# A transformer layer on one core: loops written out, the output projection between K and Q, the last pair's ending spread over FFN groups

## The chip, the cores and the metric

The kernel runs on one core of a Trainium2 chip. The metric is the device time of one execution in microseconds (us); a smaller number is better. Three runs of the kernel before gave 1424.41, 1427.33 and 1428.32 us.

## The reference, cut to what matters

Four sequences of 1024 tokens with 128 features go through attention with 16 heads of 64, a layer norm with gamma and beta, a residual and a second layer norm, then a gated FFN of 384 with a residual and a last layer norm. All is float32.

```
q, k, v = split_heads(x @ w_q), split_heads(x @ w_k), split_heads(x @ w_v)
attn = softmax(einsum('bnqd,bnkd->bnqk', q, k) * 64 ** -0.5)
o = merge_heads(einsum('bnqk,bnkd->bnqd', attn, v))
y = layernorm(o @ w_proj + b_proj + x, 1e-6) * gamma + beta
x = layernorm(x + y, 1e-5)
h = silu(x @ wg.T) * (x @ wu.T)          # weights are int32 / 127
out = layernorm(x + h @ wd.T, 1e-5)
```

## The kernel before

**Pairs.** Attention is cut into 32 pairs: a pair is two heads of one sequence, so there are 8 pairs a sequence. A pair `p` on PE is `pair` (line 876 ff.). It does work for three pairs at once. For pair `n = p + 1` it projects K (`project`, L743, 6 matmuls), Q (`project_q`, L743, 6 matmuls) and V (`project_values`, L750) from x and weights that are split into a high and a low float16 part; for pair `r = p - 2` it projects the output (`project_o`, L849); for pair `p` it makes 16 score tiles. Before each score tile stands a "couple" for pair `n`: `max_tiles` (L790) computes the scores again at float16 precision in the other orientation, so that DVE can reduce them to the maximum of each row (`tile_max`, L1022).

**A score tile** (`score`, L810 and L815) is 8 matmuls that run two at a time: k_hi q_hi, k_lo q_hi, k_hi q_lo, and ones times the negative row maximum. ACT takes the exp of it into `probs` (L598), a ring of 8 slots. `VISITS` says when the probabilities are multiplied with V (`weigh`, L830): eight tiles behind step 8, eight behind step 15. PSUM is full: score tiles, K, O, V and the spread sum take turns in two slots (`RING_USERS`, `ring_free`), and the couples take turns in two others, of which one holds the bank `o_ps` that `weigh` writes. So the first `weigh` of a run waits for `row_max`, DVE's reduction of the last couple that lay in that bank (couple 7 for run 1), and `project_q` writes `side`, which overlaps both couples.

**Sums.** POOL adds the probability tiles up (L486), 14 adds a pair. ACT and DVE split the sum in two float16 parts (`split_sum`, L614 and L1044), PE spreads it over the partitions (`spread_sum`, L841) behind step 8, ACT keeps it (L620), it goes through DRAM for a cheap reciprocal (SP's queue and `invert`, L1039), comes back as `row_inv`, and DVE multiplies it to the output (`norm_o`, L1053). `project_o` and DVE's `add_y` (L1058) follow.

**Order.** Each engine's program is written by hand, in order, with semaphores. `over_pairs` writes out pairs 0, 1 and 2 and the last pair 31, and runs pairs 3 to 30 in a loop of 14 iterations with two pairs each; there the waits compare semaphores with register values. `Pair` computes those values. On DVE the order in a pair is `part_k`, `part_q`, `add_y`, the 16 reductions with the two sum splits behind reduction 8, `join_max`, `norm_o`.

**The ending.** The FFN runs over 8 groups of 512 tokens (`over_groups`, also with a loop in its middle). For a group PE turns x1 (`turn`, L935), computes gate and up in three blocks (`gate_up`, L946) and down (`down`, L955); ACT does silu (L691), DVE `hidden` (L1187) and the statistics of three layer norms (L1151, L1158) and `second_apply` (L1177), POOL `rstd_of` (L502 to L512) and `add_x` (L520, L523), ACT applies the first and third norm (L669). Group g works on norms of groups g+1 and g+2 ahead. The last pair has no pair after it: DVE and POOL share its adds (one head each), and its sum, reciprocal, norm, projection and addition stand in the groups 0 and 1 with functions of their own (`norm_end`, `project_end`, `add_end`), which work in eight parts.

Of the kernel before, what the change touches and what calls it, by code (L numbers as in the profile page):

```python
# [16 lines left out]
def attention_ffn_program(nc, x, w_q, w_k, w_v, w_proj, b_proj, ln_gamma, ln_beta, w_gate, w_up, w_down, out):  # L17
# [23 lines left out]
    KT = S // 128  # L41
# [15 lines left out]
    with ExitStack() as ctx:  # L57
# [79 lines left out]

        gate_ps = bank[0:2 * HB:2]
# [52 lines left out]
        end_inverted = sem("end_inverted")  # L191
# [3 lines left out]
        end_normed = sem("end_normed")  # L195
        end_projected = sem("end_projected")
        end_added = sem("end_added")
# [115 lines left out]
        def over_pairs(eng, pair, last_pair):  # L313

            for k in range(3):
                pair(Pair(eng, k // 2, k % 2), k, False)
            with eng.Fori(1, (PAIRS - 2) // 2) as i:  # L320
                kept = {}
                for off in (1, 2):
                    this = Pair(eng, i, off)
                    this.kept = kept
                    pair(this, 2, False)
            last_pair(Pair(eng, LAST // 2, LAST % 2))

        def over_groups(eng, step):

            def alone(number):
                step(Pair(eng, 0, number), lambda k: 0 <= number + k < GROUPS)

            alone(0)
            alone(1)
            with eng.Fori(1, GROUPS // 2 - 1) as i:
                kept = {}
                for off in range(2):  # L340
                    g = Pair(eng, i, off)
                    g.kept = kept
                    step(g, lambda k: True)
            for number in range(GROUPS - 2, GROUPS + 1):
                alone(number)
# [86 lines left out]

# [11 lines left out]
        def _(pool):  # L444
# [820 lines left out]
```

## Time and profile before

| what | value |
|---|---|
| median of 3 runs | 1427.33 us |
| profiled execution | 1425.68 us |
| its span | 1423.9 us |
| PE busy | 1347.4 us (95%) |
| POOL busy | 1197.6 us (84%) |
| DVE busy | 1088.2 us (76%) |
| ACT busy | 813.4 us (57%) |

The span is what the profiler saw between the first and the last instruction; the execution around it is 1.78 us longer. Busy shares are means over the whole span. PE's matmuls overlap in the record, so two matmuls that start together and last 0.38 us can follow each other every 0.22 us; starts are the better reading.

### The profile page before, as it was taken

What the parts mean: (1) busy time and instruction counts of PE and PEld (TensorE: products, weight loads), DVE (VectorE), ACT (ScalarE), POOL (GpSimd) and SP (SyncE); (2) the same over time, 40 slices, a digit from 0 to 9 for tenths busy, and PEclk for the clock granted to TensorE, in tenths of its full rate; (3) what the DMA queues carried; (4) which work ended last, traced back from release to release, by engine and by line L of the source; (5) the groups of instructions that cost most, each with busy time, mean ns of one, the idle gap of its engine ahead of it and who ended that gap; (6) DMA issues with size and microseconds to landing.
All of it is one profiled execution on the core that took longest, in us unless ns stands there. A gap on an engine that the chain in (4) does not pass through costs nothing.

```text
span 1423.9 us, 26705 instructions
## 1 busy us (share of the span) xinstructions
PE 1347.4 (95%) x9481; PEld 575.9 (40%) x9481; DVE 1088.2 (76%) x1063; ACT 813.4 (57%) x911; POOL 1197.6 (84%) x566
## 2 busy tenths in 40 slices
PE   4899999999999999999999999999999999997796
PEld 2334444334444444434444444433444444432454
DVE  5677777788878777778877877778887877777774
ACT  3366555666556655566655655565665565555354
POOL 5389989988888888988888888998888888898463
PEclk9899999999999999999999999999999999999799
DMA  4000000010000000010000000100000000000001
GB/s 145 7 9 24 24 24 24 23 35 17 8 22 23 23 23 23 23 37 15 9 21 22 23 23 23 37 23 23 15 8 22 23 23 23 17 17 18 0 23 38
DMA packets 43214, 34.13 MB, mean 24 GB/s; under 512 B 20784, under 2 KB 38320, under 8 KB 43184
## 3 DMA queue, kind: packets, MB, share of 16 engines
q1 hardware_dynamic: 41376, 31.39, 8.0%
q10 hardware_dynamic: 1808, 2.36, 0.5%
q8 instruction: 16, 0.26, 0.1%
q14 instruction: 14, 0.11, 0.0%
HBM read 22.81 MB, written 2.35 MB: 18 GB/s over the span
## 4 chain that ended last, share of the span: by engine, by line
PE 66%; DVE 16%; issue 10%; ACT 5%; POOL 2%; DMA 1%; DVEq 0%; ACTq 0%; POOLq 0%; SPq 0%
PE ps L810 23%; PE ps L830 17%; PE ps L815 7%; DVE sum_split L1044 7%; PE ps L790 7%; PE ps L743 5%; DVE y_tok L1058 3%; PE ps L841 2%; PE ps L849 2%; ACT sum_split L614 2%; DVE k_lo L1017 1%; ACT k_hi L569 1%; DVE tile_max L1022 1%; DVE q_lo L1011 1%; PE ps L955 1%
## 5 line engine op out<-in xcount | busy, mean ns | idle before, releaser
L486 POOL TENSOR_TENSOR prob_sum<-prob_sum,probs 128x1024 f32<-128x1024 f32 (+1 forms) x384 | 973.0, 2534 | 33.3 <-POOL prob_sum L486 0.5
L1022 DVE TENSOR_REDUCE tile_max<-ps 128x2 f32<-128x1024 f32 x512 | 591.0, 1215 | 64.8 <-PE ps L790 61.2
L598 ACT ACTIVATE probs<-ps 128x1024 f32<-128x1024 f32 x512 | 522.7, 1023 | 62.4 <-PE ps L815 29.8
L830 PE MATMUL ps<-probs,v_slot 128*64 128x512 f32 x2048 | 455.2, 595 | 0.0
L830 PEld LDWEIGHTS ps<-probs,v_slot 128*64 128x64 f32 x2048 | 153.9, 137 | 263.0 <-issue 224.7
L486 POOL TENSOR_TENSOR prob_sum<-probs 128x1024 f32<-128x1024 f32 (+1 forms) x64 | 149.5, 2335 | 116.6 <-ACT probs L598 116.5
L1044 DVE TENSOR_TENSOR sum_split<-prob_sum,sum_split 128x1024 f16<-128x1024 f32 x64 | 196.4, 3107 | 18.4 <-ACT sum_split L614 18.2
L790 PE MATMUL ps<-k_hi,q_hi 64*128 64x512 f16 x1024 | 197.5, 383 | 11.6 <-DVE tile_max L1022 11.4
L810 PE MATMUL ps<-q_hi,k_hi 64*128 64x512 f16 x1024 | 196.6, 381 | 5.6 <-ACT probs L598 2.3
L810 PE MATMUL ps<-q_hi,k_lo 64*128 64x512 f16 x1024 | 194.2, 376 | 0.0
L810 PE MATMUL ps<-q_lo,k_hi 64*128 64x512 f16 x1024 | 194.2, 376 | 0.0
L815 PE MATMUL ps<-m_tile,ones 64*128 64x512 f16 x1024 | 194.2, 376 | 0.0
L605 ACT ACTIVATE o_raw<-ps 128x512 f32<-128x512 f32 x64 | 38.2, 597 | 268.8 <-PE ps L830 268.8
L1053 DVE TENSOR_TENSOR o_norm<-o_raw,row_inv 128x1024 f32<-128x1024 f32 x31 | 83.6, 2696 | 81.4 <-DMA row_inv<-inv_dram 81.4
L1017 DVE SCALAR_TENSOR_TENSOR k_lo<-ps,k_hi 128x1024 f16<-128x1024 f32 x32 | 39.2, 1225 | 107.9 <-ACT k_hi L569 107.9
L810 PEld LDWEIGHTS ps<-q_hi,k_hi 64*128 64x128 f16 x1024 | 49.3, 93 | 166.9 <-ACT probs L598 141.5
L743 PE MATMUL ps<-x_slot,w_slot 128*128 128x512 f16 x372 | 85.9, 380 | 0.3 <-ACT wd_t L638 0.3
L790 PEld LDWEIGHTS ps<-k_hi,q_hi 64*128 64x128 f16 x1024 | 49.7, 94 | 86.7 <-DVE tile_max L1022 18.9
L815 PEld LDWEIGHTS ps<-m_tile,ones 64*128 64x128 f16 x1024 | 49.8, 94 | 60.7
L810 PEld LDWEIGHTS ps<-q_lo,k_hi 64*128 64x128 f16 x1024 | 49.8, 94 | 60.6
L575 ACT ACTIVATE v_slot<-ps 128x1024 f32<-128x1024 f32 x32 | 32.8, 1024 | 67.0 <-PE ps L750 67.0
L849 PE MATMUL ps<-wp_slot,o_norm 128*128 128x128 f32 x496 | 62.3, 280 | 4.9 <-DVE o_norm L1053 4.9
(92 smaller groups left out, 952.2 us busy)
## 6 DMA issues: line engine op xcount, KB each, us to landing
row_inv<-inv_dram SPq DMA_DIRECT2D x62, 256.0 KB, 3.8
w_slot<-w_split SPq DMA_DIRECT2D x31, 192.0 KB, 2.2
x_tok<-in_L_attn_x_dram SPq DMA_DIRECT2D x4, 512.0 KB, 13.6
x_slot<-x_split SPq DMA_DIRECT2D x4, 512.0 KB, 2.9
wp_slot<-in_L_attn_w_proj_dram SPq DMA_DIRECT2D x32, 64.0 KB, 2.1
out_dram<-x_split SPq DMA_DIRECT2D x8, 256.0 KB, 2.3
m_tile<-max_rows SPq DMA_DIRECT2D x64, 2.0 KB
sum_t<-row_sum SPq DMA_DIRECT2D x62, 4.0 KB, 2.0
```

The costliest lines, as they stand in the source:

```text
L486: pool.tensor_tensor(tot, a, probs[:, kt, heads, :], ALU.add).then_inc(summed, 1)
L598: act.activation(probs[:, step % KT, :, :], ring_of(f"S{step}").rearrange("p (h n) -> p h n", h=2), ACT.Exp).then_inc(exped, 1)
L743: mm = pe.matmul(dst[:, c * 512:(c + 1) * 512], w[:, wp, :], x_hl[:, xp, c * 512:(c + 1) * 512], start=t == 0, stop=t == 2)
L790: mm = pe.matmul(couple_of(m)[:, h * 512:(h + 1) * 512], q_hi[n.parity][ROWS[h], qt * 128:(qt + 1) * 128], k_hi[n.parity][ROWS[h], half * ...
L810: pe.matmul(dst[:, h * 512:(h + 1) * 512], k[s][ROWS[h], keys], q[s][ROWS[h], queries], start=t == 0, stop=False)
L815: mm = pe.matmul(dst[:, h * 512:(h + 1) * 512], ones[ROWS[h], :], m_tile[s][ROWS[h], queries], start=False, stop=True)
L830: mm = pe.matmul(o_ps[ROWS[h], :], v_slot[p.parity][:, kt, ROWS[h]], probs[:, kt, h, :], start=kt == 0, stop=kt == KT - 1)
L849: mm = pe.matmul(dst[:, t * D:(t + 1) * D], o_norm[:, t * 128:(t + 1) * 128], wp_slot[q.parity][:, :], start=True, stop=True)
L1017: dve.scalar_tensor_tensor(out=k_lo[n.parity][:, :], in0=src, scalar=1 / W_SCALE, in1=k_hi[n.parity][:, :], op0=ALU.mult, op1=ALU.subtract ...
L1022: dve.tensor_reduce(tile_max[:, m // 2::KT, m % 2], couple_of(m).rearrange("p (h n) -> p h n", h=2), AX_X, ALU.max).then_inc(row_max, 1)
L1044: dve.tensor_tensor(sum_split[:, 1, c, :, :], prob_sum[q.parity][:, c, :, :], sum_split[:, 0, c, :, :], ALU.subtract).then_inc(sum_low, 1)
L1053: dve.tensor_tensor(o_norm[:, :], o_raw[r.parity][:, :], row_inv[:, :], ALU.mult).then_inc(o_normed, 1)
```

## The change

- `over_pairs` and `over_groups` write out everything: 31 pairs and the last one, 9 group steps. No loop and no register value is left in them.
- On PE `project_o(r)` moves between the projection of K and that of Q; on DVE `add_y(r)` moves between `part_k` and `part_q`.
- On PE the couples of steps 0 to 8 stand behind the score tile of their step; those of steps 9 to 15 stay ahead of it.
- The last pair's sum goes the way of all other pairs (`split_sum`, `spread_sum`, `keep_sum`, `invert`, DRAM, `norm_o`, `project_o`, `add_y`), with its steps in groups 1 to 4; `norm_end`, `project_end` and `add_end` go. It uses the banks `late` of the third gate and up blocks, so PE waits in groups 2 and 4 for all of `hidden` of the group before.
- In the last pair the first norms of groups 0 and 1 stand earlier on DVE, POOL and ACT; the `turn` of group 0 goes ahead of `project_o` of pair 30.
- x1 has three buffers instead of two, and in a group DVE does `second_apply` of the next group ahead of `add_x1` of the previous one. silu, hidden and x1 lie in other tiles.

```diff
@@ tiles of the FFN
-        sil = stage[:, 0:HB * GROUP]
-        h_buf = [stage[:, (1 + s) * HB * GROUP:(2 + s) * HB * GROUP] for s in range(2)]
-        x1_buf = [a[0][:, :].bitcast(F32) for a in (q_hi, q_lo)]
-        x1_t = [a[0][:, :].bitcast(F32) for a in (k_hi, k_lo)]
+        sil = [sil_a[:, 0:GROUP], sil_a[:, GROUP:2 * GROUP], sil_b[:, 0:GROUP]]
+        h_buf = [h_all[:, s * HB * GROUP:(s + 1) * HB * GROUP] for s in range(2)]
+        x1_buf = [a[0][:, :].bitcast(F32) for a in (q_hi, q_lo, k_lo)]
+        x1_t = [a[0][:, :].bitcast(F32) for a in (k_hi, m_tile)]
+        late = ps[:, 4 * 512:6 * 512]
@@ over_pairs
-            for k in range(3):
-                pair(Pair(eng, k // 2, k % 2), k, False)
-            with eng.Fori(1, (PAIRS - 2) // 2) as i:
-                ...
-            last_pair(Pair(eng, LAST // 2, LAST % 2))
+            for number in range(LAST):
+                pair(Pair(eng, 0, number), min(number, 2), False)
+            last_pair(Pair(eng, 0, LAST))
@@ over_groups
-            alone(0)
-            alone(1)
-            with eng.Fori(1, GROUPS // 2 - 1) as i:
-                ...
-            for number in range(GROUPS - 2, GROUPS + 1):
-                alone(number)
+            for number in range(GROUPS + 1):
+                def has(k, number=number):
+                    return 0 <= number + k < GROUPS
+                step(Pair(eng, 0, number), has)
@@ SP, behind the pairs
             fetch_wp(LAST)
+            fetch_sums(LAST)
+            spread_inverse(LAST)
@@ POOL, last pair
+                if last:
+                    rstd_of(g0, 0, True)
 ...
+                        if last and done == 1:
+                            rstd_of(g1, 0, True)
                         if last and done == 7:
-                            rstd_of(g0, 0, True)
+                            add_x(g0)
                         if last and done == 8:
-                            add_x(g0)
-                        if last and done == 11:
+                            add_x(g1)
+                        if last and done == 10:
                             rstd_of(g0, 1, False)
-                            rstd_of(g1, 0, True)
                 if last:
-                    add_x(g1)
+                    rstd_of(g1, 1, False)
@@ ACT, last pair and groups
+                    if step == 8 and last:
+                        first_norm(Pair(act, 0, 0))
+                        first_norm(Pair(act, 0, 1))
                     if step == 8:
                         keep_o(p, 0, behind < 2)
-                    if step == 11 and last:
-                        first_norm(Pair(act, 0, 0))
+                if last:
+                    turn_kept(Pair(act, 0, 0))
                 keep_o(p, 1, False)
 ...
                 if has(0):
                     silu(g, 0)
+                if g.number == 1:
+                    split_sum(end, 0, True)
+                    split_sum(end, 1, True)
+                if g.number == 2:
+                    keep_sum(end, late, False)
@@ PE, pair
                     project(w_slot[n.parity], x_slot, 1, ring_of("K"), k_proj)
-                    project_q(n)
                 if behind == 2:
                     ring_free(p, "O", absent)
                     project_o(r, ring_of("O"))
                 if not last:
+                    project_q(n)
                     ring_free(p, "V", absent)
                     project_values(w_slot[n.parity], x_slot, ring_of("V"))
                 for step in range(STEPS):
-                    if not last:
+                    if not last and step > KT:
                         max_tiles(n, step)
                     score(p, step, absent)
+                    if not last and step <= KT:
+                        max_tiles(n, step)
@@ PE, groups
+                if g.number == 2:
+                    pe.wait_ge(h_ready, g.times(HB))
+                    spread_sum(end, late)
+                if g.number == 4:
+                    pe.wait_ge(h_ready, g.times(HB))
+                    project_o(end, late)
                 if has(-1):
                     down(g.step(-1))
 ...
                 if g.number == 0:
+                    pe.wait_ge(o_kept, 2 * PAIRS)
+                    pe.wait_ge(y_added, LAST)
+                if g.number == 2:
                     pe.wait_ge(sum_kept, PAIRS)
+                if g.number == 4:
+                    pe.wait_ge(y_added, PAIRS)
                 if has(0):
                     gate_up(g, 2)
-            turn(Pair(pe, 0, 0))
+            over_pairs(pe, pair, lambda p: pair(p, 2, True))
+            turn(Pair(pe, 0, 0))
+            project_o(end.step(-1), side)
@@ DVE, pair, last pair and groups
                 part_k(n, ring_of("K"))
-                part_q(n)
                 if behind == 2:
                     add_y(r, ring_of("O"))
+                part_q(n)
 ...
                 add_y(r, ring_of("O"))
+                dve.wait_ge(y_added, PAIRS - PB)
+                first_norm(g0)
+                first_norm(g1)
 ...
+                        if done == 7:
+                            second_stats(g0)
+                        if done == 10:
                             invert(q)
+                            second_stats(g1)
                         if done == 12:
                             second_apply(g0)
-                norm_o(q)
-                add_y(q, side)
+                        if done == 13:
+                            norm_o(q)
 ...
-                if has(1):
+                if has(1) and g.number != 0:
                     second_stats(g.step(1))
-                if has(2):
+                if has(2) and g.number != 4:
                     first_norm(g.step(2))
                 if has(0):
                     hidden(g, 0)
                 if g.number == 0:
+                    add_y(end.step(-1), side)
+                if g.number == 4:
+                    add_y(end, late)
+                    dve.wait_ge(y_added, PAIRS)
+                    first_norm(g.step(2))
+                if has(1):
+                    second_apply(g.step(1))
                 if has(-1):
                     add_x1(g.step(-1))
 ...
                 if g.number == 1:
-                    dve.wait_ge(end_added, 2)
+                    split_sum(end, 0)
+                    split_sum(end, 1)
+                if g.number == 2:
+                    invert(end)
+                if g.number == 3:
+                    norm_o(end)
```

## Rows read from the trace of the kernel before

**Rows 1.** The page: busy time of an engine (share of the span), and an instruction queue.
```profile
PE 1347.4 (95%) x9481; PEld 575.9 (40%) x9481; DVE 1088.2 (76%) x1063; ACT 813.4 (57%) x911; POOL 1197.6 (84%) x566
...
q8 instruction: 16, 0.26, 0.1%
```
**Rows 2.** Timeline of PE, written-out pair 2: start, us, engine, line, what, count.
```profile
123.46 2.76 PE L743 MATMUL ps<-x_slot,w_slot 128*128 128x512 f16 x12
126.06 1.95 PE L849 MATMUL ps<-wp_slot,o_norm 128*128 128x128 f32 x16
127.85 1.50 PE L750 MATMUL ps<-w_slot,x_slot 128*128 128x128 f16 x24
129.28 0.39 PE L790 MATMUL ps<-k_hi,q_hi 64*128 64x512 f16 x2
129.73 0.39 PE L810 MATMUL ps<-q_hi,k_hi 64*128 64x512 f16 x2
...
139.34 7.09 PE L830 MATMUL ps<-probs,v_slot 128*64 128x512 f32 x32
146.25 1.03 PE L841 MATMUL ps<-sum_split,ones 128*64 128x512 f16 x8
...
161.95 2.76 PE L743 MATMUL ps<-x_slot,w_slot 128*128 128x512 f16 x12
```
**Rows 3.** Timeline of PE, a loop pair that starts at 559.43, and the last pair's start.
```profile
567.65 0.38 PE L790 MATMUL ps<-k_hi,q_hi 64*128 64x512 f16 x2
568.01 0.39 PE L810 MATMUL ps<-q_hi,k_hi 64*128 64x512 f16 x2
...
575.91 7.09 PE L830 MATMUL ps<-probs,v_slot 128*64 128x512 f32 x32
583.36 1.05 PE L841 MATMUL ps<-sum_split,ones 128*64 128x512 f16 x8 [0.36 <-DVE sum_split L1044]
...
1274.91 2.05 PE L849 MATMUL ps<-wp_slot,o_norm 128*128 128x128 f32 x16
```
**Rows 4.** Timeline of DVE, pair 2.
```profile
127.32 1.23 DVE L1011 SCALAR_TENSOR_TENSOR q_lo<-ps,q_hi 128x1024 f16<-128x1024 f32 x1
...
129.72 10.46 DVE L1022 TENSOR_REDUCE tile_max<-ps 128x2 f32<-128x1024 f32 x9
140.37 4.53 DVE L1044 TENSOR_TENSOR sum_split<-prob_sum,sum_split 128x1024 f16<-128x1024 f32 x2 [0.20 <-ACT sum_split L614]
```
**Rows 5.** Timeline of DVE, the loop pair.
```profile
576.87 6.34 DVE L1044 TENSOR_TENSOR sum_split<-prob_sum,sum_split 128x1024 f16<-128x1024 f32 x2 [0.58 <-ACT sum_split L614]
```
**Rows 6.** Timeline of ACT, pair 2.
```profile
126.26 1.02 ACT L563 ACTIVATE q_hi<-ps 128x1024 f16<-128x1024 f32 x1 [0.27 <-PE ps L743]
129.39 1.02 ACT L575 ACTIVATE v_slot<-ps 128x1024 f32<-128x1024 f32 x1 [2.10 <-PE ps L750]
```
**Rows 7.** Timeline of POOL, pair 2, then the loop pair.
```profile
132.99 2.35 POOL L486 TENSOR_TENSOR prob_sum<-probs 128x1024 f32<-128x1024 f32 x1 [1.28 <-ACT probs L598]
135.49 16.60 POOL L486 TENSOR_TENSOR prob_sum<-prob_sum,probs 128x1024 f32<-128x1024 f32 x6
...
571.60 16.25 POOL L486 TENSOR_TENSOR prob_sum<-prob_sum,probs 128x1024 f32<-128x1024 f32 x6
```
**Rows 8.** Timeline of PE, the ending: project_o of pair 30, gate_up of groups 0, 2, 7.
```profile
1316.60 3.78 PE L849 MATMUL ps<-wp_slot,o_norm 128*128 128x128 f32 x16 [4.91 <-DVE o_norm L1053]
...
1321.92 2.07 PE L946 MATMUL ps<-k_hi,wg_t 128*128 128x512 f32 x2 [0.69 <-ACT k_hi L685]
...
1355.58 1.02 PE L946 MATMUL ps<-k_hi,wg_t 128*128 128x512 f32 x2
...
1403.01 1.02 PE L946 MATMUL ps<-k_lo,wg_t 128*128 128x512 f32 x2
```
**Rows 9.** Busy time by stretch: length, PE, PEld, DVE, ACT, POOL, granted clock, DMA.
```profile
1355.50:1403.00 47.50, 42.59 (x201) 26.04 (x200) 34.80 (x152) 25.49 (x56) 29.69 (x55) 1.00 0.10 28
```
**Rows 10.** Timeline of DVE, last pair: second_apply of group 0.
```profile
1310.79 1.13 DVE L1177 TENSOR_SCALAR q_hi<-x_split,mean_var,rstd 128x128 f32<-128x128 f32 x4 [2.43 <-POOL rstd L507]
```
**Rows 11.** Timeline of ACT, last pair: first_norm of group 0.
```profile
1300.13 1.63 ACT L669 ACTIVATE x_split<-y_tok,shift,rstd 128x128 f32<-128x128 f32 x4
```

More of the change, by code:

```diff
@@ L690, in silu @@
                     act.wait_ge(h_ready, g.times(HB, j + 1 - HB))
-                act.activation(sil[:, j * GROUP:(j + 1) * GROUP], gate_ps[j], ACT.Silu).then_inc(silu_done, 1)
+                act.activation(sil[j], gate_ps[j], ACT.Silu).then_inc(silu_done, 1)
             def group(g, has):
@@ L708, in _ @@
             end = Pair(act, LAST // 2, LAST % 2)
-            turn_kept(Pair(act, 0, 0))
-            first_norm(Pair(act, 0, 1))
-            split_sum(end, 0, True)
-            split_sum(end, 1, True)
-            keep_sum(end, side, False)
             over_groups(act, group)
@@ L913, in pair @@
                         spread_sum(q, ring_of("SPREAD"))
-                if last:
-                    project_o(q, side)
-            over_pairs(pe, pair, lambda p: pair(p, 2, True))
             end = Pair(pe, LAST // 2, LAST % 2)
-            def project_end(half):
-                for t in range(KT // 2):
-                    part = half * (KT // 2) + t
-                    pe.wait_ge(end_normed, part + 1)
-                    mm = pe.matmul(down_ps[:, t * D:(t + 1) * D], o_norm[:, part * 128:(part + 1) * 128],
-                                   wp_slot[end.parity][:, :], start=True, stop=True)
-                mm.then_inc(end_projected, 1)
             def turn(g):
@@ L1171, in second_apply @@
                 dve.wait_ge(rstd_done[1], g.times(1, 1))
-                if not g.early:
-                    dve.wait_ge(x1_turned, g.times(1, -1))
-                    dve.wait_ge(r2_ready, g.times(1, -1))
+                if g.number >= 3:
+                    dve.wait_ge(x1_turned, g.times(1, -2))
+                    dve.wait_ge(r2_ready, g.times(1, -2))
                 for t in range(GT):
                     cols = slice(t * D, (t + 1) * D)
-                    last = dve.tensor_scalar(x1_buf[s][:, cols], r1_buf[s][:, cols], mean_var[1][s][:, t, 0:1],
+                    last = dve.tensor_scalar(x1_buf[g.number % 3][:, cols], r1_buf[s][:, cols], mean_var[1][s][:, t, 0:1],
                                              rstd[1][s][:, t:t + 1], ALU.subtract, ALU.mult)
@@ L1194, in add_x1 @@
                     dve.wait_ge(out_ready, g.times(1, -1))
-                dve.tensor_tensor(r2_buf[s], down_ps, x1_buf[s], ALU.add).then_inc(r2_ready, 1)
+                dve.tensor_tensor(r2_buf[s], down_ps, x1_buf[g.number % 3], ALU.add).then_inc(r2_ready, 1)
             def third_stats(g):
@@ L1199, in third_stats @@
                 stats_of(g, 2, split_tiles(r2_buf[g.parity]))
+            end = Pair(dve, LAST // 2, LAST % 2)
             def group(g, has):
-                if g.number == 0:
-                    end = Pair(dve, LAST // 2, LAST % 2)
-                    for h in range(2):
-                        split_sum(end, h)
-                if g.number == 1:
-                    add_end(1)
-                if has(1):
+                if has(1) and g.number != 0:
                     second_stats(g.step(1))
-                if has(2):
+                if has(2) and g.number != 4:
                     first_norm(g.step(2))
-                if g.number == 0:
-                    norm_end(0, 1)
-                    second_apply(g.step(1))
                 if has(0):
@@ L1218, in group @@
                 if g.number == 0:
-                    norm_end(2, 3)
+                    add_y(end.step(-1), side)
[5 more added lines that the diff above has]
+                    second_apply(g.step(1))
                 if has(-1):
                     add_x1(g.step(-1))
-                if has(1) and g.number != 0:
-                    second_apply(g.step(1))
                 if has(-1):
```

63 lines of the change are left out of this document (5 added, 58 removed).

## The prediction

> **What bounds the kernel now.** I read the page first: PE is busy 95% of the span [rows 1], so only PE's own idle time and what ends it can give much. Then PE's timeline in two places: pair 2, which is written out already, and a pair of the loop. Both do the same 304 matmuls. Pair 2 takes 161.95 - 123.46 = 38.49 us [rows 2]; the 28 loop pairs (3 to 30) take (1274.91 - 161.95) / 28 = 39.75 us [rows 2, 3]. So a loop pair loses 1.26 us. The reader is to see two places in rows 3: a score tile starts 0.36 us after its couple (568.01 - 567.65) where two matmuls last 0.217 (twelve take 126.06 - 123.46); and the sum spreading starts 7.45 us after the weighing (583.36 - 575.91) where pair 2 needs 6.91. Last, PE's timeline behind the last pair, where the idle time is coarse [rows 8, 9].
>
> All times below are counted from the first K matmul of a pair, M0, M1, ... are the couples of max scores, S0, S1, ... the score tiles.
>
> **Edit 1: everything written out.** In the loop a wait against a register's value puts register arithmetic ahead of the exp, and PE's step of 1.08 (four fp16 products and a couple, 5 x 0.216) leaves an exp no room: the tile two steps on comes 0.14 late [rows 3]. In straight code this goes. It is at every second of the first tiles and smaller behind the weighing, some 0.7 a pair. The rest of the 1.26, about 0.54, is the spreading (7.45 against 6.91), which waits for DVE's two sum splits: 6.34 in the loop [rows 5], 4.53 in pair 2 [rows 4], where the first split slipped in just ahead of a POOL add. That is luck of phase and is worked out again below. Written out alone, a pair would lie between 38.5 and 39.05: 28 x 0.7 to 28 x 1.26, 20 to 35 us.
>
> What it costs: program bytes. The page shows 16 instruction packets of 16 KB on q8 [rows 1], for four written-out pairs, a loop body of two and both ends: about 2.5 a pair, 65 for the 26 bodies that are new. Pair 2 has its two or three of them and is the fastest pair, so I take nothing; the upper end is a rival below.
>
> The Trainium skill ("Runtime: NRT & Kernel Launch", section on instruction fetch mechanics) says the other thing for loops: a taken branch out of the two-page window makes the engine wait for a fetched page, so unrolling gains at each back edge. [...]
>
> **Edit 2: project_o between K and Q, score tile ahead of couple.** Work on PE is the same, the order is not. K ends at 1.30 (half of 126.06 - 123.46), O takes 1.79, so Q runs 3.09 to 4.39 and V (1.43) to 5.82 [rows 2]. ACT's q_hi starts 0.20 behind Q's end and takes 1.02 [rows 6]: 4.59 to 5.61. DVE's k_lo and the add to y are over by about 4.9, so q_lo runs 5.65 to 6.87 [rows 4]. S0 needs the add to y and starts at 5.82; M0 needs q_lo and waits from 6.69 to 6.90, 0.21 us. v_slot is kept by 6.95 (0.11 behind V, 1.02 long), so S1 starts at 7.12. In pair 2 M0 went at 5.82, S0 waited to 6.27 and S1 came at 7.36. Up to here the new order is 0.23 ahead.
>
> Then comes what I take for the main cost. The weighing writes the bank in which M7 lies, so its first matmul waits for the reduction of M7. In the old order M7, S7, M8 and S8 go ahead of it: 2.16 us. Now M7 comes behind S7 and only S8 and M8 lie between: 1.30 from M7's start to the weighing. A reduction needs 0.44 from its couple's start and lasts 1.21, 1.65 together, so there is a wait of 0.35 even with DVE on time. DVE is not: nine take 10.46, and after the first this is (10.46 - 1.31 - 1.21) / 7 = 1.13 each against PE's 1.08. M0 at 6.90 is reduced from 7.34, the second from 8.47, the eighth from 8.47 + 6 x 1.13 = 15.25 to 16.46. PE would begin to weigh at 5.82 + 9.94 + 0.09 = 15.85 (9 x 5 x 0.216 = 9.72, and the 0.21 of M0); it begins at 16.5. A wait of 0.65; pair 2 began at 15.88, the loop at 16.48.
>
> Behind it: DVE reduces M8 from 16.38 and is ready for the splits at 17.51. POOL's first add stood at 9.53 in pair 2; S1 is 0.24 earlier, so 9.29, and the adds follow in 2.50 [rows 7]: one runs 16.79 to 19.15. Splits and adds lengthen each other: six adds take 16.60 where 5 x 2.50 + 2.36 is 14.86. In the loop an add ended at 578.83 (571.60 and three adds at 2.41) [rows 7] and both splits at 583.21 [rows 5], 4.38 later, with the spreading 0.15 behind. Here that is 19.15 + 4.38 + 0.15 = 23.7. PE is ready at 16.5 + 6.91 = 23.4: a wait of 0.3 (bounds 0, as in pair 2, and 0.95, an add that had just begun). The rest of the pair is pair 2's, spreading and second run: 161.95 - 146.25 = 15.70.
>
> Sum: 16.5 + 6.91 + 0.3 + 15.70 = 39.42 us (16.50 is 16.51 unrounded). POOL's 14 adds, three of them stretched by (16.60 - 14.86) / 2, make 14 x 2.50 + 3 x 0.87 = 37.6, so POOL still waits for exp 1 and the phase repeats. 28 pairs: 28 x (39.42 - 39.75) = -9.2. Pairs 0 to 2 were straight already and get only the cost: 0.65, 1.0 and 0.93, +2.6. Together -6.6; bounds: a pair of 38.5, which is -35, and one of 40.1, about +14.
>
> SP's queue: no DMA is added in a pair; the wp fetch waits for a project_o that comes 1.3 us earlier, and o_norm must now be ready at 1.30 of the next pair, not 2.60. In pair 2's spacing it is ready 1.5 us ahead.
>
> **Edit 3: the ending.** Counted from the last pair's start, 1274.91. Before: gate_up of group 0 at 47.0, of group 2 at 80.7, of group 7 at 128.1, end at 149.0 [rows 8]. Groups 2 to 6 take (1403.01 - 1355.58) / 5 = 9.49 each; groups 0 and 1 take 33.7, because the last pair's split, spreading, eight reciprocals, norm and projection are all there, mostly with PE idle.
> - The first_norm of ACT between exps 11 and 12 (1.63) [rows 11] goes behind exp 8, where ACT waits for the weighing anyhow: -1.25 on PE.
> - project_o of pair 30 waited 4.91 for o_norm, because norm_o stood behind DVE's wait of 2.43 for POOL [rows 8, 10]. Now the stats are taken before the adds and POOL does its part between them, but norm_o still comes behind second_apply and one more wait for r1. With the turn in front, PE waits 2 to 3. gate_up of group 0 at 42, -5 (bounds -2 and -6.5).
> - Groups 0 to 7 now take x1 three deep, second_apply ahead of add_x1: the turn waits less. DVE and POOL (29.69 busy in 47.5 [rows 9], most of the rest waits for ACT's norm in the middle of its chain) stay near 9.2 a group. Seven of them are 64.4; spreading 1.0 with 2 of waiting for the splits, and project_o 1.8, of which part is hidden under POOL: about 68 against 81.1, -13 (bounds -4: every added wait is also POOL's, since first_norm of group 6 is queued behind add_y; and -20: PE alone, 7 x 8.3 + 2.8). The added waits: in groups 2 and 4 PE waits for all of hidden before the second gate_up; down and the turn are queued behind, and DVE's add_x1 waits for those.
> - The tail behind group 7's gate_up, 20.9, stays.
> Sum -18 (bounds -6 and -26).
>
> **Total.** -6.6 - 18 = -24.6 on the profiled execution's 1425.68 gives 1401. The median of the runs shown lies 1.65 above it (0.1%); I name 1402.
>
> **Rivals.**
> - A, the forecast, 0.60. Own range 1390 to 1415.
> - B, the reduction of M7 is no limit (or DVE's backlog vanishes) and the splits meet POOL well: pairs at 38.5. -35 + 0.5 - 18: 1373. For it: pair 2 ran so. Against: 1.65 against 1.30. 0.17.
> - C, the ending gives little (bound -6) and the spreading waits 0.15 more, which is +4 over the pairs: -8.6, 1417. Of its chance 0.05 lies above 1421.4, within 0.3% of no change. For it: the whole chain of POOL, ACT, DVE is in order. 0.13.
> - D, slower: pages of program come late on PE. It decides from 24.6 / 65 = 0.38 us a page. If PE waited 1 us at each, 1401 + 65 = 1466. Against it: pair 2 has none. 0.04. The other ways past 1430 (splits at their worst, a pair of 40.1, with an ending that gives nothing: 1426 + 14 = 1440) 0.06.
>
> Within 0.3% of the time before is what this measurement cannot tell from no change. Faster 0.84 (A, B and most of C), same 0.06, slower 0.10. The range goes from B's edge to C's: 1372 to 1420.
>
> **What would show it.** Step 1: in the straight pairs couple and score tile stand 0.216 apart everywhere, L784 to L788 leave no register work. Step 2: an idle of about 0.65 at the first weighing, released by DVE's tile_max, once a pair; about 0.2 at M0, released by q_lo; 0.3 at the spreading; pairs of 39.4. Pairs of 38.5 mean B. Step 3: gate_up of group 0 some 42 behind the last pair's start and of group 7 near 110. Wrong altogether: gaps on PE with no releaser, or q8 pages with a gap beside each.

## The result, and the profile after

The changed kernel takes 1416.02 us (median of 5 runs, 1413.11 to 1416.77) against 1427.33 (5 runs, 1424.41 to 1428.32): ratio 0.992, 95% interval [0.9901, 0.9938]. It is faster by 0.8%, 11.3 us where 25 were forecast. Its profiled execution took 1413.29 us, with a span of 1411.4: 12.4 less than the profiled one of before. That is the number to take apart, by places where a new pair starts on PE:

| stretch on PE | before | after | difference | forecast |
|---|---|---|---|---|
| start to pair 1 | 85.74 | 89.37 | +3.6 | +0.65 |
| pairs 1 to 30 | 1189.17 | 1181.69 | -7.5 | -7.3 |
| last pair's start to the end of the span | 149.0 | 140.3 | -8.7 | -18 |
| outside the span | 1.78 | 1.89 | +0.1 | 0 |

The page: PE's busy share has not risen, and the instruction queue fetches 75 packets where [rows 1] has 16.

```profile
PE 1327.5 (94%) x9481; PEld 588.4 (42%) x9481; DVE 1067.7 (76%) x1048; ACT 814.5 (58%) x911; POOL 1194.9 (85%) x566
...
q8 instruction: 75, 1.23, 0.4%
```

PE's timeline of a pair that was in the loop before (start, duration, engine, line, operation, tiles, count). The pair starts at 561.86, the next at 601.26.

```profile
561.86 1.47 PE L729 MATMUL ps<-x_slot,w_slot 128*128 128x512 f16 x6
563.16 1.95 PE L835 MATMUL ps<-wp_slot,o_norm 128*128 128x128 f32 x16
564.95 1.46 PE L729 MATMUL ps<-x_slot,w_slot 128*128 128x512 f16 x6
566.24 1.50 PE L736 MATMUL ps<-w_slot,x_slot 128*128 128x128 f16 x24
567.68 0.39 PE L796 MATMUL ps<-q_hi,k_hi 64*128 64x512 f16 x2
...
568.34 0.38 PE L801 MATMUL ps<-m_tile,ones 64*128 64x512 f16 x2
568.78 0.39 PE L776 MATMUL ps<-k_hi,q_hi 64*128 64x512 f16 x2
569.01 0.38 PE L796 MATMUL ps<-q_hi,k_hi 64*128 64x512 f16 x2
...
577.43 0.38 PE L776 MATMUL ps<-k_hi,q_hi 64*128 64x512 f16 x2
578.51 7.09 PE L816 MATMUL ps<-probs,v_slot 128*64 128x512 f32 x32 [0.70 <-DVE tile_max L998]
585.54 1.05 PE L827 MATMUL ps<-sum_split,ones 128*64 128x512 f16 x8
...
601.26 1.47 PE L729 MATMUL ps<-x_slot,w_slot 128*128 128x512 f16 x6
```

The reader is to see three places. The first couple comes 0.44 us behind the last quarter of its score tile (568.78 - 568.34), where its followers need 0.22: a wait of 0.22 for q_lo, which ends at 568.73 (567.50 + 1.23) in the rows of DVE below. The weighing starts 1.08 us behind the last couple (578.51 - 577.43) with a wait of 0.70. The spreading comes 7.03 behind the weighing, where [rows 2] has 6.91 and [rows 3] 7.45; it is 0.14 behind the end of DVE's two sum splits (585.40). The pair takes 601.26 - 561.86 = 39.40 us, and so do all 29 from pair 2 on, to 0.02. DVE in the same pair:

```profile
567.50 1.23 DVE L987 SCALAR_TENSOR_TENSOR q_lo<-ps,q_hi 128x1024 f16<-128x1024 f32 x1 [0.72 <-ACT q_hi L546]
569.22 10.28 DVE L998 TENSOR_REDUCE tile_max<-ps 128x2 f32<-128x1024 f32 x9 [0.49 <-PE ps L776]
579.41 5.99 DVE L1020 TENSOR_TENSOR sum_split<-prob_sum,sum_split 128x1024 f16<-128x1024 f32 x2
```

And PE's waits over the whole span (line, releaser: us in total, times, longest):

```profile
PE ps L816 <- DVE tile_max L998: 21.5, 31, 0.7
```

31 waits of 0.7, where the kernel before had none. The ending, PE:

```profile
1299.35 7.09 PE L816 MATMUL ps<-probs,v_slot 128*64 128x512 f32 x32
1309.22 1.04 PE L910 MATMUL ps<-ident,q_hi 128*128 128x128 f32 x4 [2.78 <-DVE q_hi L1132]
1313.10 3.50 PE L835 MATMUL ps<-wp_slot,o_norm 128*128 128x128 f32 x16 [2.85 <-DVE o_norm L1029]
1316.44 1.02 PE L921 MATMUL ps<-k_hi,wg_t 128*128 128x512 f32 x2
...
1323.82 1.12 PE L910 MATMUL ps<-ident,q_lo 128*128 128x128 f32 x4 [3.78 <-DVE q_lo L1132]
1324.73 1.92 PE L921 MATMUL ps<-k_hi,wg_t 128*128 128x512 f32 x2
...
1390.49 1.02 PE L921 MATMUL ps<-m_tile,wg_t 128*128 128x512 f32 x2
```

The same stretch on DVE and POOL, and its granted clock (length, busy times of PE, PEld, DVE, ACT, POOL, clock, DMA):

```profile
1306.17 3.00 DVE L1132 TENSOR_SCALAR q_hi<-x_split,mean_var,rstd 128x128 f32<-128x128 f32 x4
1309.09 1.75 DVE L1088 TENSOR_TENSOR prob_sum<-prob_sum,probs 128x512 f32<-128x512 f32 x1
1310.77 2.28 DVE L1029 TENSOR_TENSOR o_norm<-o_raw,row_inv 128x1024 f32<-128x1024 f32 x1
```
```profile
1306.11 5.85 POOL L468 TENSOR_TENSOR prob_sum<-prob_sum,probs 128x512 f32<-128x512 f32 x4
```
```profile
1309.30:1316.40 7.10, 4.25 (x20) 3.86 (x21) 5.51 (x11) 2.37 (x3) 6.31 (x7) 0.52 0.00 0
```

PE waits three times, 2.78, 2.85 and 3.78. At the end of the first, and late in the third, the granted clock falls to the lower of its two levels (0.5 of full, 1.2 GHz) and stays there for 6.8 us each: project_o's sixteen matmuls last 3.50 where [rows 2] has 1.95, a gate block 1.92 where others have 1.02. In the kernel before, the clock was at that level for 20.5 us of the same stretch, in three parts, so this is not new; the changed kernel has 13.7. DVE's four second_apply instructions last 3.00 beside POOL's additions; in [rows 10] they last 1.13. From the last pair's start, which is at 1271.06, gate_up of group 0 comes at 45.4 (forecast 42), of group 7, the last row above, at 119.4 (forecast 110), the end at 140.3.

### The profile page after: what moved, and what is told of

The parts are those of the page before. It is cut to its first block, busy times and chain, and to the rows that moved or that the text cites. A ratio compares the mean times of both kernels' runs of the same rounds, so it can differ in the third digit from the quotient of the medians.

```text
span 1411.4 us, 23701 instructions
## 1 busy us (share of the span) xinstructions
PE 1327.5 (94%) x9481; PEld 588.4 (42%) x9481; DVE 1067.7 (76%) x1048; ACT 814.5 (58%) x911; POOL 1194.9 (85%) x566
## 3 DMA queue, kind: packets, MB, share of 16 engines
q8 instruction: 75, 1.23, 0.4%
## 4 chain that ended last, share of the span: by engine, by line
PE 62%; DVE 26%; POOL 6%; ACT 3%; issue 1%; DMA 1%; POOLq 0%; ACTq 0%; DVEq 0%; SPq 0%
PE ps L816 29%; DVE tile_max L998 21%; PE ps L796 10%; PE ps L729 6%; PE ps L776 4%; PE ps L835 4%; POOL prob_sum L468 4%; PE ps L801 3%; DVE q_lo L987 3%; PE ps L827 2%; ACT q_hi L546 2%; PE ps L921 2%; POOL rstd L490 1%; PE ps L930 1%; DMA x_tok<-in_L_attn_x_dram 1%
## 5 line engine op out<-in xcount | busy, mean ns | idle before, releaser
L816 PE MATMUL ps<-probs,v_slot 128*64 128x512 f32 x2048 | 455.2, 595 | 21.5 <-DVE tile_max L998 21.5
L816 PEld LDWEIGHTS ps<-probs,v_slot 128*64 128x64 f32 x2048 | 167.2, 137 | 271.5 <-issue 227.6
L1020 DVE TENSOR_TENSOR sum_split<-prob_sum,sum_split 128x1024 f16<-128x1024 f32 x64 | 186.2, 2948 | 1.2 <-ACT sum_split L597 1.2
L796 PEld LDWEIGHTS ps<-q_hi,k_hi 64*128 64x128 f16 x1024 | 49.1, 93 | 129.3 <-ACT probs L581 112.8
L729 PE MATMUL ps<-x_slot,w_slot 128*128 128x512 f16 x372 | 91.8, 384 | 0.3 <-ACT wd_t L621 0.3
L546 ACT ACTIVATE q_hi<-ps 128x1024 f16<-128x1024 f32 x32 | 32.7, 1023 | 62.6 <-PE ps L729 62.6
## 6 DMA issues: line engine op xcount, KB each, us to landing
x_tok<-in_L_attn_x_dram SPq DMA_DIRECT2D x4, 512.0 KB, 13.1
```

Of the source, the lines that this page charges most:

```text
L546: act.activation(q_hi[n.parity][:, :], side, ACT.Copy, scale=Q_SCALE).then_inc(q_high, 1)
L729: mm = pe.matmul(dst[:, c * 512:(c + 1) * 512], w[:, wp, :], x_hl[:, xp, c * 512:(c + 1) * 512], start=t == 0, stop=t == 2)
L796: pe.matmul(dst[:, h * 512:(h + 1) * 512], k[s][ROWS[h], keys], q[s][ROWS[h], queries], start=t == 0, stop=False)
L816: mm = pe.matmul(o_ps[ROWS[h], :], v_slot[p.parity][:, kt, ROWS[h]], probs[:, kt, h, :], start=kt == 0, stop=kt == KT - 1)
L1020: dve.tensor_tensor(sum_split[:, 1, c, :, :], prob_sum[q.parity][:, c, :, :], sum_split[:, 0, c, :, :], ALU.subtract).then_inc(sum_low, 1)
```

## The experiments

All ratios are to the kernel before, run on the same chip beside them.

**The three edits apart.** Which part gives, and which costs? First the kernel before with nothing changed but its loops:

```diff
# e4_before_written_out: before.py
-            for k in range(3):
-                pair(Pair(eng, k // 2, k % 2), k, False)
-            with eng.Fori(1, (PAIRS - 2) // 2) as i:
-                ...
+            for number in range(LAST):
+                pair(Pair(eng, 0, number), min(number, 2), False)
                 ...                    # over_groups is written out as well
```

> The kernel before, with pairs and groups written out and nothing else changed. Theory 1 (register arithmetic on ACT costs 0.7 us a pair, the rest is the phase of the splits): a pair takes 38.5 to 39.05, 20 to 35 us less than before, 1392 to 1407; no fetch stall appears on PE. Rival (instruction fetch costs what register work did): pairs stay at 39.5 or more, with gaps on PE that nothing releases.

1392.75 us (4 runs, 1389.00 to 1395.67), ratio 0.9767 [0.9744, 0.9789]. Pairs take 38.49 and the ending 147.9. 75 instruction packets, none with a gap beside it on PE. So this edit alone gives 33 us, and everything else in the change together takes two thirds of that back.

Then the changed kernel with the old order in its pairs:

```diff
# e2_old_pair: after.py
                     project(w_slot[n.parity], x_slot, 1, ring_of("K"), k_proj)
+                    project_q(n)
                 ...
-                    project_q(n)
 ...
-                    if not last and step > KT:
+                    if not last:
                         max_tiles(n, step)
                     score(p, step, absent)
-                    if not last and step <= KT:
-                        max_tiles(n, step)
# DVE
+                part_q(n)
                 if behind == 2:
                     add_y(r, ring_of("O"))
-                part_q(n)
```

> The changed kernel with the pair of before: K, Q, O, V, couples ahead of score tiles, part_q ahead of add_y; written out, with the new ending. Theory 1 (both moves of edit 2 together cost what writing out gives): a pair takes 38.5 us if the sum splits meet POOL's adds as in pair 2 of before, up to 39.0 if not; 28 to 30 pairs at 0.9 to 0.4 less, so 12 to 27 us below the changed kernel, 1389 to 1404. Rival (a loop pair was slow for another reason, pair 2 ran fast only by its place): pairs from pair 3 on take 39.3 to 39.7 and the time is within 5 us of the changed kernel's.

1388.23 us (4 runs, 1383.76 to 1389.25), ratio 0.9739 [0.9722, 0.9755]. Its pairs take 38.49, its ending 141.7, which is 6.2 less than e4's. That is what the new ending is worth in the profiled executions; by the medians it is 4.5, as e2's profiled execution (1383.76) is the fastest of its four. An ending is read from one execution here and can be some us off for that. Another 1.1 (149.0 to 147.9) came with the groups written out. Against the changed kernel (0.992 [0.9901, 0.9938]) the new order in the pairs costs some 27 us: 29 pairs of 0.91 and one of 1.37 (39.09 - 37.72) make 27.8. PE in such a pair, start to start: the weighing to the spreading 6.92, the rest 15.70, as in [rows 2].

```profile
563.25 7.09 PE L816 MATMUL ps<-probs,v_slot 128*64 128x512 f32 x32
570.17 1.03 PE L827 MATMUL ps<-sum_split,ones 128*64 128x512 f16 x8
...
585.87 2.76 PE L729 MATMUL ps<-x_slot,w_slot 128*128 128x512 f16 x12
```

Against this, the changed pair (39.40) is 0.77 late at the weighing (16.65 from its start, not 15.88), 0.11 more at the spreading, and 0.02 behind it: 0.91 with the rounding. Two things that DVE does lie behind this, and both begin with the first couple, at 6.92 of the pair instead of 5.82. One is the reduction of couple 7, which the weighing waits for. The other is the sum splits: in the old order they end 21.4 into the pair [rows 4] and PE spreads at 22.8, unheld; in the new they end at 23.54, since both now run beside POOL's additions (5.99, not 4.53), and the spreading follows at 23.68. So a cure for the wait at the weighing alone would win nothing: PE would wait for the splits instead. This is read from the trace and was not run by itself.

Next each of the two moves alone:

```diff
# e1_couple_first: after.py           # e3_kqov_score_first: after.py
-  if not last and step > KT:         -  K, project_o, Q, V
+  if not last:                       +  K, Q, project_o, V
       max_tiles(n, step)             -  DVE: part_k, add_y, part_q
   score(p, step, absent)             +  DVE: part_k, part_q, add_y
-  if not last and step <= KT:
-      max_tiles(n, step)
```

> The changed kernel with every couple ahead of its score tile again; project_o stays between K and Q. Theory 1 (the bank of couple 7 sets the first weighing): the wait for tile_max at the weighing (0.7 us, 31 times) goes, but couple 0 must wait for q_lo (6.90) and everything behind it starts one couple later, so the weighing starts at about 16.7 of a pair instead of 16.5 and a pair takes 39.3 us, between 39.2 and 39.6: no gain, since the loss only moves to the wait for q_lo, some 1.1 us at couple 0. Theory 2 (the order of couple and score tile alone is the loss): a pair takes 38.5 to 38.8 and the kernel 18 to 25 us less than the changed one.

> The changed kernel with K, Q, O, V and part_q ahead of add_y, but score tiles ahead of the couples of run 1. Theory 1: score tile 0 waits for add_y to 6.27, couple 0 follows at 7.13 and couple 7 is reduced only at 16.7, so the wait for tile_max at the weighing stays (about 0.8) and a pair takes 39.4 to 39.7. Rival (the place of project_o is the loss, through the later q_lo): the wait for tile_max is much shorter than 0.6 and a pair takes under 39.0.

e1: 1414.47 us (2 runs), ratio 0.992 [0.99, 0.994], pairs of 39.35. e3: 1420.87 us (3 runs), 0.996 [0.9941, 0.9979], pairs of 39.61. The waits of e1, then those of e3:

```profile
PE ps L776 <- DVE q_lo L985: 30.0, 29, 1.0
```
```profile
PE ps L816 <- DVE tile_max L998: 21.5, 31, 0.7
PE ps L796 <- DVE y_tok L1034: 12.4, 30, 1.3
```

With project_o between K and Q, q_lo comes late: the first couple, if it goes first, waits 1.03 once a pair (30.0 / 29). The score tile ahead of it covers most of this and puts the wait in front of the weighing, 0.69 (21.5 / 31). Against 38.49, e1's move alone costs 0.87 a pair and e3's 1.12, where both together cost 0.91. The two costs do not add, and neither move alone is better. e1 has no wait at the weighing at all and e3 has it to the tenth, so it comes with the couple behind the score tile. In e3 the couple is late for another reason: score tile 0 stands ahead of it and waits for add_y.

**The new order in a loop.** If 39.40 is what the order takes, the loop's own cost should be hidden under it:

```diff
# e5_after_loop: after.py, pairs only
-            for number in range(LAST):
-                pair(Pair(eng, 0, number), min(number, 2), False)
+            for k in range(3):
+                pair(Pair(eng, k // 2, k % 2), k, False)
+            with eng.Fori(1, (PAIRS - 2) // 2) as i:
+                ...                    # two pairs an iteration, as before
```

> The changed kernel with pairs 3 to 30 in the loop of before again; the order of edit 2 and the new ending stay. Theory 1 (with the new order the weighing waits for couple 7 anyway, so the late exps of the loop hide partly behind that wait): a loop pair takes 39.7 to 40.0 against 39.40, some 8 to 17 us more than the changed kernel, where the old order loses 1.26 a pair to the loop. Rival (loop cost and order cost simply add): pairs of 40.6, 34 us more.

1416.51 us (3 runs), ratio 0.9935 [0.9912, 0.9957]: the changed kernel's own 0.992 within the interval. Pairs take 39.58 and 39.45 in turn, 39.52 on average, less than the 39.7 to 40.0 expected, with 16 instruction packets. In the loop the new order gains 0.23 a pair (39.75 to 39.52); written out it loses 0.91. The wait at the weighing is still there at half its length. DVE ends the reduction of couple 7 at the same place (16.50 and 16.57 into the pair, 16.50 in the changed kernel), while PE is ready for the weighing at some 16.2 and 16.4 instead of 15.95. So what the loop costs PE ahead of the weighing is hidden under this wait:

```profile
PE ps L822 <- DVE tile_max L1004: 10.3, 31, 0.7
```

**Couples earlier still.** Would more distance between couple 7 and the weighing help?

```diff
# e8_couple_two_ahead: e2_old_pair
+                    if not last and step == 0:
+                        max_tiles(n, 0)
+                    if not last and step < KT:
+                        max_tiles(n, step + 1)
-                    if not last:
+                    if not last and step > KT:
                         max_tiles(n, step)
                     score(p, step, absent)
```

> The kernel of e2_old_pair with couples 0 and 1 ahead of score tile 0, and couple m + 1 ahead of tile m up to tile 7, so that the wait of tile 0 for add_y has work in it. Theory 1 (0.23 us of wait per pair is filled, the reduction of couple 7 has more room; exp 6 may make tile 8 wait 0.15): a pair takes 38.25 to 38.45, 1 to 7 us less over 30 pairs. Rival (the shift of DVE against POOL costs the luck of the splits): pairs of 38.8 to 39.0 with a wait for sum_split at the spreading.

1432.03 us (4 runs), ratio 1.0053 [1.0033, 1.0073]: slower than the kernel before. Pairs of 40.03.

```profile
PE ps L827 <- DVE sum_split L1022: 22.4, 30, 2.1
PE ps L776 <- DVE tile_max L1000: 18.5, 44, 1.7
```

Neither the theory (38.25 to 38.45) nor its rival (38.8 to 39.0) had this. One couple ahead, PE waits for a buffer of the couples and takes DVE's step of 1.13, so the weighing starts at 16.53 and not at 15.87. DVE starts the sum splits at 17.61, not at 16.90, because ACT's split ends only at 17.58. Both then run beside POOL's additions, and the spreading waits 0.75. Of the places tried, the old one is the best: behind the score tile the couples cost 1.1 a pair (e3), one step ahead 1.5.

**The ending: clock.** PE waits three times there and its clock falls. Matmuls without use in the waits keep PE at work:

```diff
# e6_filled_idle: e2_old_pair (e10_after_filled: the same in after.py)
+            fill(bank[0], 12)
             turn(Pair(pe, 0, 0))
+            fill(bank[0], 12)
             project_o(end.step(-1), side)
 ... # group 0
+                if g.number == 0:
+                    fill(turn_ps, 16)
                 if has(1):
                     turn(g.step(1))
```

> The kernel of e2_old_pair with 40 fp16 matmuls of no use (12, 12 and 16, results never read) where PE idles in the ending: ahead of the turn of group 0, ahead of project_o of pair 30 and ahead of the turn of group 1. Theory 1 (the low clock after those gaps costs the ending, not only the waits): the granted clock stays at its upper level there, project_o takes 1.8 instead of 3.3 us and the three gate_up blocks at 1.7 a matmul pair go back to 0.86; the ending is 2.5 to 4.5 us shorter than in e2_old_pair (141.7 from the last pair's start). Rival (DVE and POOL bound the stretch, PE only waits longer): the ending changes by less than 1 us although the clock is up.

> The changed kernel with 12, 12 and 16 matmuls without use in the idle time of its ending (ahead of the turn of group 0, of project_o of pair 30, of the turn of group 1). Theory (low clock in that ending costs about 3.7 us, whatever the pairs do): 1412.5, the ending 136.5 us instead of 140.3, the pairs at 39.40. Rival (the gain that the old pair showed there was the luck of where the low intervals fell): 1416.

e6: 1382.13 us (2 runs), ratio 0.9698 [0.9659, 0.9738], its ending 138.0 against 141.7. e10, the changed kernel itself: 1411.06 us (4 runs), 0.9896 [0.9879, 0.9913], its ending 136.7 against 140.3. The times alone do not tell e10 from the changed kernel, as the intervals touch; the traces do, with 3.6 in both. In e10, the stretch (of nearly that length) and project_o in it:

```profile
1311.00:1318.00 7.00, 6.36 (x35) 4.02 (x36) 5.59 (x11) 2.37 (x3) 6.27 (x7) 1.00 0.01 2
```
```profile
1314.88 2.05 PE L835 MATMUL ps<-wp_slot,o_norm 128*128 128x128 f32 x16 [0.64 <-DVE o_norm L1037]
```

The clock is 1.00 where it was 0.52, and project_o takes 2.05, not 3.50. DVE's and POOL's work has not moved.

**The ending: DVE beside POOL.** Does the 3.00 of second_apply set PE's waits? Two waits on POOL keep its additions away from it:

```diff
# e11_apart_alone: e2_old_pair; e9_adds_apart: e6_filled_idle, with fillers of 12, 10 and 10
                         pool.wait_ge(exped, p.times(STEPS, c * KT + kt + 1))
+                        if last and done == 11:
+                            pool.wait_ge(x1_ready, 1)
 ... # add_x
                 pool.wait_ge(t_ready, g.times(1, 1))
+                if g.number == 2:
+                    pool.wait_ge(x1_ready, 2)
```

> The version with the old pair and the new ending, without fillers, with POOL's two waits of the kernel before in this list alone. Theory: DVE's second_apply of groups 0 and 1 takes 1.13 each, the idle time of PE in the ending is 3.3 us less, 1385; if the clock falls for shorter stretches too, 1383. Rival (the idle time only moves behind another step): 1388.

> The filled version (old pair, everything written out, new ending, matmuls in the idle time of the ending) with two waits more on POOL: its add 11 of the last pair waits until DVE's second_apply of group 0 is done, and its two x additions for group 2 wait until second_apply of group 1 is done. The fillers behind them are 10 and 10 instead of 12 and 16. Theory (DVE's four second_apply instructions take 3.00 us beside POOL's additions where they take 1.13 alone, and PE waits for each): both take about 1.13; project_o starts some 1.4 us earlier (41.9 to 42.0 us behind the last pair's start; the reciprocal's way through DRAM then sets it), gate_up of group 0 at 43.9 instead of 45.3, turn of group 1 at 49.5 instead of 52.7, the ending 3.2 us shorter: 1379. Rival (DVE's length there is hidden, the next one in the chain of ACT, POOL and DVE gives the time back by group 3): gate_up of group 7 no earlier than 116.5, 1382.

e11: 1381.61 us (4 runs), ratio 0.9692 [0.9676, 0.9708], its ending 136.2 against e2's 141.7. One low-clock stretch is gone as well (6.8 us are left ahead of group 7, where e2 has 13.7), so this is the expectation with the clock in it, 1383, and 1.4 us better. e9: 1380.62 us (5 runs, 1378.38 to 1381.99), 0.9678 [0.9664, 0.9693]. The instruction by buffer (x count: ns shortest/median/longest, first and last start), in the changed kernel and then in e11:

```profile
L1132 DVE TENSOR_SCALAR q_hi<-x_split,mean_var,rstd x12: 333/342/1283, 1306.2 to 1379.0; 128x128 f32<-128x128 f32 x12
L1132 DVE TENSOR_SCALAR q_lo<-x_split,mean_var,rstd x12: 333/340/1420, 1320.7 to 1387.9; 128x128 f32<-128x128 f32 x12
```
```profile
L1134 DVE TENSOR_SCALAR q_hi<-x_split,mean_var,rstd x12: 338/341/345, 1280.1 to 1347.4; 128x128 f32<-128x128 f32 x12
L1134 DVE TENSOR_SCALAR q_lo<-x_split,mean_var,rstd x12: 336/340/341, 1293.3 to 1356.3; 128x128 f32<-128x128 f32 x12
```

In the changed kernel an instruction of 0.34 us that meets one of POOL's additions (1.26) lasts 1.18 to 1.42. It is not slowed in proportion: each of the four lengthened ones ends 0.08 or 0.09 us behind the end of an addition. The Trainium skill ("SBUF — State Buffer", section "SBUF: two separate sides") says this of DVE's and GpSimd's shared port: "The shared pair is an **exclusive lock**, not a bandwidth split". The trace agrees for these additions, with 1.28 against 0.34. For POOL's short instructions it does not: four of second_apply, from 1333.12 on, keep their 0.34 beside one of `rstd_of` on 128x4 that lasts 1.00.

PE's timeline of e9, the same places:

```profile
1284.44 2.05 PE L839 MATMUL ps<-wp_slot,o_norm 128*128 128x128 f32 x16 [1.24 <-DVE o_norm L1039]
1286.33 1.02 PE L923 MATMUL ps<-k_hi,wg_t 128*128 128x512 f32 x2
...
1291.93 0.60 PE L912 MATMUL ps<-ident,q_lo 128*128 128x128 f32 x4
...
1307.05 1.05 PE L831 MATMUL ps<-sum_split,ones 128*64 128x512 f16 x8 [2.06 <-DVE sum_split L1030]
1308.04 4.57 PE L932 MATMUL ps<-wd_t,w_split 128*128 128x128 f32 x24
```

From the last pair's start (1242.53), project_o is at 41.9, gate_up of group 0 at 43.8, the turn of group 1 at 49.4: the expected places. Group 7 is reached at 115.4, not 117.2 as in e6. This is below the rival's 116.5, so the theory stands, but the ending is only 1.8 shorter where 3.2 was expected. Another 1.6 went where the last row shows: behind the wait of 2.06 for the sum split the clock fell for 3.4 us, and down took 4.57 where it took 2.94 in e6 after the same wait. By their times e6, e9 and e11 cannot be told apart. They are the fastest versions run, all well below the kernel before and the changed one.

**The ending: group 4.** From gate_up of group 4 to that of group 5 the changed kernel takes 14.4 us. In PE's timeline project_o takes 1.9 of them, and PE stands still three times: 0.88 ahead of project_o, 1.55 at the turn of group 5 for second_apply, which DVE does behind add_y and its statistics, and 1.27 for the x1 that ACT keeps. One edit on the last of these:

```diff
# e7_act_group4: e2_old_pair, ACT
-                if has(2):
+                if has(2) and g.number != 4:
                     first_norm(g.step(2))
                 ...
+                if g.number == 4:
+                    first_norm(g.step(2))
```

> The kernel of e2_old_pair; in group 4 ACT does first_norm of group 6 behind turn_kept of group 5 instead of ahead of silu 1. Theory 1 (in group 4 ACT's queue is blocked by first_norm of group 6, which waits for add_y, its statistics and POOL, and x1 of group 5 is kept late): gate_up of group 5 starts about 1.3 us earlier and the ending is 1 to 2 us shorter. Rival (POOL's chain through first_norm 6 is the limit, so the time comes back in group 5): less than 0.5 us by group 7.

1388.03 us (2 runs), 0.974, as e2. The ending of its profiled execution is 144.3, 2.6 more than e2's; 2.3 of that lie ahead of group 4, where its clock was low for longer. PE's timeline, gate_up of groups 4, 5 and 7, and the turn of group 6:

```profile
1330.82 1.13 PE L921 MATMUL ps<-k_hi,wg_t 128*128 128x512 f32 x2 [0.26 <-ACT k_hi L671]
...
1343.88 1.02 PE L921 MATMUL ps<-m_tile,wg_t 128*128 128x512 f32 x2
...
1352.82 0.66 PE L910 MATMUL ps<-ident,q_hi 128*128 128x128 f32 x4 [2.41 <-DVE q_hi L1132]
...
1363.95 0.59 PE L921 MATMUL ps<-m_tile,wg_t 128*128 128x512 f32 x1
```

Group 5 comes after 13.1 us, not 14.4, and group 7 after 33.1, where the changed kernel needs 32.8. The rival holds: the norm put back returns as a wait of 2.41 for the turn of group 6.

## Why the forecast was right or wrong

- **Edit 1 was right, at the upper end of its bounds.** Written out alone, a pair was to lie between 38.5 and 39.05. It takes 38.49 (e4): 28 x 1.26 = 35 in the pairs and 33 in the time, so both the 0.7 of register work and the 0.54 at the sum splits go. No gap beside any of the 75 packets: rival D did not come. Against the written-out kernel of the same order, a loop iteration of two pairs costs 2.5 us in the old order (e4) and 0.24 in the new (e5), where PE's wait for DVE ahead of the weighing hides part of it. By the Trainium skill ("Runtime: NRT & Kernel Launch", section "Instruction fetch mechanics") a taken branch waits for its page when the page is not there yet. Neither loop shows that case: between 245 and 1280 us of the kernel before, and of e5, the instruction queue q8 fetches no packet at all (q14 fetches four of 8 KB), and the pair with the branch at its end is the shorter of the two (39.69 against 39.81, 39.46 against 39.58). What such a fetch would cost stays open.
- **Edit 2 was right to 0.02.** 39.42 forecast, 39.40 measured. The places agree too: the first couple at 6.92 (6.90), the weighing at 16.65 (16.5), the sum splits from 17.55 to 23.54 (17.51 to 23.53), the spreading at 23.68 (23.7). The wait at the weighing is 0.70 (forecast 0.65), the wait for q_lo 0.22 (0.21), that for the sum splits 0.12 (0.3, bounds 0 and 0.95). The last is short by about what the weighing is late, because the end of the splits sets the place of the spreading. So the wait at the weighing was rightly foreseen, but calling it the main cost was not right: the length of the pair hangs on the splits, which meet POOL's additions. Rival B, pairs of 38.5, is excluded for this order and is exactly what the old order gives. What the forecast did not say plainly, though its two numbers imply it, is that edit 2 takes 27 us back from edit 1. It summed both against the loop and so got a small gain where there is a large gain and a large loss.
- **Edit 3 failed.** The step "Sum -18 (bounds -6 and -26)" measured -8.7. Rival C (bound -6 for the ending, 1417 in all) came nearest to the time; it had the ending roughly right, but the 0.15 more at the spreading that it added did not come. "gate_up of group 0 at 42" came at 45.4 and "about 68" for seven groups was 74.0. Two costs were not in the working. First, the clock: durations were taken from stretches at full clock and put behind waits of 2 to 3 us, where the trace of before already shows a low clock (its project_o of pair 30 lasts 3.78 in [rows 8], against 1.95 in [rows 2]). It costs 3.6 (e10). Second, DVE's second_apply beside POOL's additions: 3.00 and 3.04, where [rows 10] has 1.13, as POOL had only `rstd_of` on 128x4 under way then and no addition. The change put POOL's additions in that place, and they lengthened the instruction that PE waits for. Taking it away gives 5.5, with one low stretch fewer (e11); with fillers 1.8, or 3.4 if the 1.6 of the new low stretch is taken off (e9). So the two overlap. With both away gate_up of group 0 is at 43.8 and seven groups take 71.6, against 42 and 68. Of the 9.3 that the forecast missed some 5 stays: 1.6 is e9's low stretch, and most of the rest group 4, whose 14.4 us were priced at 9.2 and a project_o of 1.8. e7 shows that one edit doesn't free it. Its three waits are named there; what would take them away stays open.
- **The start was not priced.** Pair 1 begins 3.6 us late, 0.65 of it edit 2's. K and Q of pair 0 take 4.18 us where they took 2.97, as a low-clock stretch ends at 53.3 and not at 49.1, and the rest lies ahead of them. Over the profiled executions of the versions, whose edits hardly touch the start, pair 1 begins between 86.3 and 91.1, with the kernel before at 85.74 the earliest of all. This is taken for luck of one execution; it was not tested by itself.

Together 12.2 us of shortfall in the profiled execution: 9.3 in the ending and 3.0 at the start, with 0.2 the other way in thirty pairs.

## What to carry to other kernels

Price the parts of a change against each other, not each against the kernel before: a reordering can be harmless in a loop whose overhead covers its wait (0.23 gained a pair) and cost 0.91 a pair once the loop is written out. Where a buffer passes from a reader on one engine to a writer on another, count the work between them (1.30 us here, against the 1.65 of couple and reduction) before moving either; then see which later step of the slower engine binds next. And in an ending full of waits, take durations from rows behind waits of the same length, and ask which instruction of another engine will now run beside the one that is waited for.

## What the runs showed of the hardware

- A DVE instruction of 128x128 float32 (0.34 us) lasts 1.18 to 1.42 us when it meets a POOL addition of 128x512 (1.26 us), and ends 0.08 or 0.09 us behind it; beside a POOL instruction of 128x4 (1.00 us) it keeps its 0.34.
- Behind waits of PE of 2.8 to 3.8 us the granted clock was at its lower level (1.2 GHz) for 6.8 us each in the changed kernel; with fp16 matmuls in those waits it stayed at full. Behind a wait of 2.06 it fell in one version (e9, 3.4 us) and not in two others (e6, e11), so these runs give no rule that forecasts it to a microsecond.
- 75 instruction packets on 23701 instructions cost PE nothing that the trace shows, and a loop over two pairs fetches none on q8 behind its first iteration.
